# Expert layer: which accumulating writes wait for which, by a table column built on chip

## The edit

A third column of the table is computed beside the other two: for pair number p it is 32 (`ADDED`) where p is the first pair of an expert, or lies beyond the last expert, and 0 elsewhere. It is turned and copied into `newe`. The one semaphore `added` becomes four, one for each pair of the `eo` ring. GpSimd reads pair p's value into a register and adds it to the counts that it waits for: with 32 it waits until the three pairs before p have landed, with 0 only until those four places further back have, which VectorE has already waited for. Behind every wait stands an addition of one element per partition into an unused tile `start`. VectorE's wait for `added` ahead of `zw` is dropped, and its wait ahead of `eo` names the slot's semaphore.

```diff
--- before.py
+++ after.py
@@ -1263,6 +1263,7 @@
     place(nc, m, "ewHL", [P, NE, 2, NW], F32R, m.work)
     for e, at in enumerate((112, 120, 80, 88, 96, 104, 112, 128)):
         place(nc, m, f"ew{e}", [P, NW], F32, m.work + at * KB)
+    m["newe"] = m.ids2
     place(nc, m, "tabi", [1, 2 * P], I32, m.work + 170 * KB + 256)
     place(nc, m, "zr", [P, RING, ZW], F32, m.work + 156 * KB)
     place(nc, m, "b2r", [P, NE, D], F32, 16 * KB)
@@ -1276,6 +1277,8 @@
 
 
 RING = 8
+
+ADDED = 32
 
 
 def load_rows(sp, m, sem, z_rows, pair, rep, half):
@@ -1329,7 +1332,7 @@
                             ("rtmp", [PAIRS, NE], F32), ("rmax", [PAIRS, 1], F32), ("base_i", [NE], I32),
                             ("lmax", [PAIRS, 1], F32), ("prob", [PAIRS, NE], F32), ("psum_", [PAIRS, 1], F32), ("tok_i", [PAIRS], I32),
                             ("tokf", [PAIRS], F32), ("lanei", [1], I32), ("lanef", [1], F32), ("gap", [NE], F32),
-                            ("past", [NE], F32), ("sum1", [1], F32), ("tab", [2], F32), ("tiles", [NE], F32), ("upto", [NE], F32),
+                            ("past", [NE], F32), ("sum1", [1], F32), ("tab", [3], F32), ("tiles", [NE], F32), ("upto", [NE], F32),
                             ("base_f", [NE], F32), ("pad_i", [NE], I32)):
         place(nc, m, name, [P] + shape, dt, at)
         at += max(32, 4 * shape[0] * (shape[1] if len(shape) > 1 else 1))
@@ -1514,7 +1517,7 @@
                 last.then_inc(sem.t3_mm, 1)
             segments(pe, CUTS, body)
             pe.wait_ge(sem.tab_done, 1)
-            for i in range(2):
+            for i in range(3):
                 last = nc.tensor.transpose(ps_e[0:1, 0, ts(i, P)], m.tab[:, i:i + 1], m.ident[:])
             last.then_inc(sem.tab_mm, 1)
             pe.wait_ge(sem.x4_sum, 2 * NC)
@@ -1663,6 +1666,7 @@
                         result(c - 1, rep - 1, half)
                     dve.wait_ge(sem.tab_mm, 1)
                     nc.vector.tensor_copy(m.tabi[:], ps_e[0:1, 0, 0:2 * P]).then_inc(sem.tab_done, 1)
+                    nc.vector.tensor_copy(m.newe[0:1, :], ps_e[0:1, 0, 2 * P:2 * P + BATCH]).then_inc(sem.tab_done, 1)
 
             n = [0]
 
@@ -1758,10 +1762,15 @@
                 late(nc.vector.tensor_copy(m.upto[:], m.tiles[:]))
                 for e in range(1, NE):
                     late(nc.vector.tensor_tensor(m.upto[:, e:e + 1], m.upto[:, e:e + 1], m.upto[:, e - 1:e], ALU.add))
+
+                late(nc.vector.tensor_scalar(m.past[:], m.upto[:], m.lanef[:], float(ADDED), ALU.is_equal, ALU.mult))
+                late(nc.vector.tensor_reduce(m.tab[:, 2:3], m.past[:], AX.X, ALU.add))
                 late(nc.vector.tensor_scalar(m.gap[:], m.tiles[:], -float(DUO), float(REGION), ALU.mult, ALU.add))
                 late(nc.vector.tensor_scalar(m.past[:], m.upto[:], m.lanef[:], None, ALU.is_le))
                 late(nc.vector.tensor_reduce(m.sum1[:], m.past[:], AX.X, ALU.add))
                 late(nc.vector.tensor_scalar(m.tab[:, 0:1], m.sum1[:], float(NE - 1), None, ALU.min))
+
+                late(nc.vector.scalar_tensor_tensor(m.tab[:, 2:3], m.past[:, NE - 1:NE], float(ADDED), m.tab[:, 2:3], ALU.mult, ALU.max))
                 late(nc.vector.tensor_tensor(m.past[:], m.past[:], m.gap[:], ALU.mult))
                 late(nc.vector.tensor_reduce(m.sum1[:], m.past[:], AX.X, ALU.add))
                 nc.vector.scalar_tensor_tensor(m.tab[:, 1:2], m.lanef[:], float(DUO), m.sum1[:], ALU.mult, ALU.add)\
@@ -1841,6 +1850,7 @@
 
     place(nc, m, "zw", [P, KEPT, 2, 2], F32, m.small)
     place(nc, m, "b1c", [P, 2, KS], F32, m.small + 256)
+    place(nc, m, "start", [P, HALF * NDUO], F32, m.small + 512)
     exL = (m.exL0, m.exL1)
     b1 = m.biases[:, ROWS["eb1"]:ROWS["eb1"] + NE * KS].rearrange("p (e k) -> p e k", k=KS)
 
@@ -1852,6 +1862,7 @@
 
         def __init__(self, s, u, first):
             self.p, self.rep = TURN * s + u, TURN * first + u
+            self.turn = TURN // HALF * s + (u - 1) // HALF
             self.next = TURN // HALF * s + (u + 1) // HALF + 1
 
     def steps(eng, body, cuts=CUTS):
@@ -1878,13 +1889,24 @@
             for e in range(2, NE):
                 load_expert(pool, m, d, e, sem.ew_loaded[e])
             pool.wait_ge(sem.x4_stored, 16 * NC)
-            for t in range(NSLOT):
-                if t % 2 == 0 and t >= 2:
-                    pool.wait_ge(sem.added, 16 * t)
-                pool.wait_ge(sem.eo_out, t + 1)
-                pool.indirect_dma_start(out, bass.IndirectOffsetOnAxis(ap=m.zw[:, t // 2 % KEPT, t % 2, 1:2].bitcast(I32), axis=0),
-                                        m.eo[:, t % RING], None, compute_op=ALU.add).then_inc(sem.added, 16)
-            pool.wait_ge(sem.added, 16 * NSLOT)
+
+
+            for p in range(NDUO):
+                if p > HALF:
+                    new = pool.value_load(m.newe[0:1, p:p + 1], min_val=0, max_val=ADDED)
+                for n, q in enumerate(range(max(0, p - HALF + 1), p), HALF * p):
+                    if q < HALF:
+                        pool.wait_ge(sem.added[q], ADDED)
+                    else:
+                        pool.wait_ge(sem.added[q % HALF], new + ADDED * (q // HALF))
+                    pool.tensor_tensor(m.start[:, n:n + 1], m.magic[:], m.magic[:], ALU.add)
+                for half in range(2):
+                    t = 2 * p + half
+                    pool.wait_ge(sem.eo_out, t + 1)
+                    pool.indirect_dma_start(out, bass.IndirectOffsetOnAxis(ap=m.zw[:, p % KEPT, half, 1:2].bitcast(I32), axis=0),
+                                            m.eo[:, t % RING], None, compute_op=ALU.add).then_inc(sem.added[p % HALF], ADDED // 2)
+            for p in range(NDUO - HALF, NDUO):
+                pool.wait_ge(sem.added[p % HALF], ADDED * (p // HALF + 1))
 
         @block.tensor
         def _(pe):
@@ -2006,8 +2028,6 @@
                 first = 2 * rep % RING
                 for half in range(2):
                     dve.wait_ge(sem.zr_loaded[first + half], 16 * loads)
-                if rep >= KEPT:
-                    dve.wait_ge(sem.added, 32 * (q - KEPT + 1))
                 nc.vector.tensor_copy(m.zw[:, rep % KEPT, :, 0:1], m.zr[:, first:first + 2, WEIGHT:WEIGHT + 1]).then_inc(sem.zw_kept, 1)
                 nc.vector.tensor_copy(m.zw[:, rep % KEPT, :, 1:2].bitcast(I32), m.zr[:, first:first + 2, TOKEN:TOKEN + 1].bitcast(I32))\
                   .then_inc(sem.zw_kept, 1)
@@ -2025,12 +2045,12 @@
                     nc.vector.tensor_tensor(exL[rep % 2][:, part], ps_h[:, rep % 2, part], m.exH[:, rep % 2, part].bitcast(F32), ALU.subtract)\
                       .then_inc(sem.ex_low, 1)
 
-            def result(p, rep):
+            def result(p, rep, turn):
                 e = dve.value_load(m.tabi[0:1, ds(p, 1)], min_val=0, max_val=NE - 1)
                 if rep == 0:
                     dve.wait_ge(sem.eb_loaded, 16)
                 if rep >= HALF:
-                    dve.wait_ge(sem.added, 32 * (p - HALF + 1))
+                    dve.wait_ge(sem.added[rep % HALF], ADDED * turn)
                 for half in range(2):
                     dve.wait_ge(sem.et_act, 2 * p + half + 1)
                     nc.vector.scalar_tensor_tensor(m.eo[:, (2 * rep + half) % RING], m.b2r[:, ds(e, 1)].rearrange("p o n -> p (o n)"),
@@ -2048,7 +2068,7 @@
                 if rep < NDUO:
                     hidden(p, rep)
                 if within(rep - 1, 0, NDUO):
-                    result(p - 1, rep - 1)
+                    result(p - 1, rep - 1, at.turn)
             standing(0, 0)
             turned(0, 0, 1)
             steps(dve, body)
@@ -2065,7 +2085,7 @@
 sh_mm before_done ye_act r_mm zt_mm rt_step hot_done rank_mm e_mm sh_low s2_mm t3_mm raw_placed raw_odd
 x3_high we_placed z_done z_high iota_done rank_const rt_exp xt_mm xt_act x4_stored rt_late tab_done tab_mm pad_done padded
 ew_high we_loaded pad_at ew_low eb_loaded zx_mm zx_high zx_low zw_kept w1_copied b1_copied eh_mm ex_act ex_low
-eo_mm et_act eo_out added""".split()
+eo_mm et_act eo_out""".split()
 
 
 
@@ -2107,7 +2127,7 @@
     layer0(nc, m, d, sem)
     layer1(nc, m, d, sem)
     retire(nc, sem)
-    acquire(nc, sem, L2_SEMS + L3_SEMS, (("cw2_loaded", BPC), ("w3_loaded", 2), ("zr_loaded", 8), ("ew_loaded", 8)))
+    acquire(nc, sem, L2_SEMS + L3_SEMS, (("cw2_loaded", BPC), ("w3_loaded", 2), ("zr_loaded", 8), ("ew_loaded", 8), ("added", 4)))
     layer2(nc, m, d, sem)
     z_rows = nc.dram_tensor("z_rows", (SPARE + NE * DUO, ZW), F32).ap()
     layer3_shared(nc, m, d, sem, z_rows, out)
```

## The program it belongs to

```python
flat = hidden.reshape(T, d)
router_probs = jax.nn.softmax(flat @ router_w + router_b, axis=-1)
topk_probs, topk_idx = jax.lax.top_k(router_probs, TOP_K)
weights = jnp.zeros_like(router_probs).at[jnp.arange(T)[:, None], topk_idx].add(topk_probs)
...
h1 = jax.nn.gelu(jnp.einsum('td,edh->teh', flat, rw1) + rb1[None], approximate=False)
expert_out = jnp.einsum('teh,ehd->ted', h1, rw2) + rb2[None]
mixed = jnp.einsum('ted,te->td', expert_out, weights)
return (shared_out + mixed).reshape(b, s, d)
```

## Where the time went without the edit

| what | before |
|---|---|
| median of 3 runs | 1413.26 us (1411.81 to 1414.11) |
| profiled execution: its time / its span | 1412.13 us / 1410.2 us |
| busy share PE, DVE, ACT, POOL | 84%, 54%, 50%, 32% |
| expert stage | from about 1138 us to the end |
| indirect writes `out<-eo,zw` (GpSimd) | 78, busy 133.6 us, idle ahead of them 121.4 us, of which 96.3 us ended by a landing |

### One profiled run, no edit

One profiled execution on the slowest core, in us unless ns is written; L12 is line 12 of the kernel. 1 busy time (PEld: TensorE's weight loads), 2 busy tenths in 40 slices (PEclk: granted clock), 3 DMA queues, 4 the chain that ended last, 5 costly groups with the idle time before them and its releaser, 6 DMA issues. The chain is left out here.

```text
span 1410.2 us, 22400 instructions
## 1 busy us (share of the span) xinstructions
PE 1182.8 (84%) x6575; PEld 866.0 (61%) x6584; DVE 764.2 (54%) x1485; ACT 702.9 (50%) x1384; POOL 448.2 (32%) x406
## 2 busy tenths in 40 slices
PE   3679998364976754999999899999999669999993
PEld 2533333121444532878877677777777569999993
DVE  2424447797988855443433134333433569777771
ACT  2324444473976541543542345543444368677762
POOL 2200000485337655100000222233332244555554
PEclk9999999686989886999999999999999879999997
DMA  6000000100001005123120400111113984455543
GB/s 202 1 0 1 0 1 1 59 1 0 0 1 59 1 0 179 61 90 89 59 59 0 83 23 20 36 45 45 45 54 116 276 279 82 81 87 87 86 63 39
DMA packets 79344, 85.05 MB, mean 60 GB/s; under 512 B 15405, under 2 KB 72229, under 8 KB 79141
## 3 DMA queue, kind: packets, MB, share of 16 engines
q1 hardware_dynamic: 56610, 52.08, 13.1%
q0 software_dynamic: 16608, 27.08, 9.5%
q10 hardware_dynamic: 6050, 4.99, 1.1%
HBM read 52.79 MB, written 31.33 MB: 60 GB/s over the span
## 5 line engine op out<-in xcount | busy, mean ns | idle before, releaser
L1885 POOL DMA_INDIRECT out<-eo,zw x78 | 133.6, 1713 | 121.4 <-DMA out<-eo,zw 96.3
L74 PE MATMUL ex_h<-zxH,w1c 128*128 128x256 f32 x624 | 123.8, 291 | 3.1 <-DVE w1c L2002 1.6
L1482 PE MATMUL l_e<-w2F,h3a 128*64 128x256 f32 x1024 | 115.8, 381 | 0.7 <-issue 0.7
L74 PE MATMUL ex_o<-ewHL,exH 128*128 x624 | 114.0, 283 | 0.0
L74 PEld LDWEIGHTS ex_h<-zxH,w1c 128*128 128x128 f32 x624 | 101.5, 194 | 4.9 <-DVE w1c L2002 3.0
L1137 ACT ACTIVATE h2H__5095<-l_h,biases 128x512 fp32r<-128x512 f32 x64 | 44.1, 690 | 112.8 <-PE l_h L74 108.5
L74 PEld LDWEIGHTS ex_o<-ewHL,exH 128*128 128x128 f32 x624 | 97.3, 192 | 0.0
L1799 POOL COPY w2F<-we 128x512 f32 x64 | 38.6, 618 | 178.5 <-PE l_e L1482 166.2
L1482 PEld LDWEIGHTS l_e<-w2F,h3a 128*64 128x64 f32 x1024 | 71.8, 137 | 38.0 <-issue 2.6
L416 PE MATMUL l_h<-Y,cnw 128*128 128x512 f32 x192 | 90.5, 615 | 4.1 <-PEq L303 4.1
L1026 PE MATMUL l_o<-gH,w_out 128*128 128x512 f32 x128 | 60.3, 471 | 37.0 <-POOL gL L967 36.9
(11 more groups left out here) (317 smaller groups left out, 3125.0 us busy)
## 6 DMA issues: line engine op xcount, KB each, us to landing
cw<-in_c_w SPq DMA_DIRECT2D x64, 256.0 KB, 3.0
zr<-z_rows SPq DMA_DIRECT2D x78, 129.0 KB, 2.1
z_rows<-pad SPq DMA_DIRECT2D x32, 258.0 KB, 5.9
ew<-in_ew POOLq DMA_DIRECT2D x12, 512.0 KB, 10.9
X<-in_xT SPq DMA_DIRECT2D x8, 512.0 KB, 11.1
out<-xt ACTq DMA_DIRECT2D x8, 512.0 KB
cw<-in_c_wT SPq DMA_DIRECT2D x8, 256.0 KB, 6.8
raw_w<-in_f_w SPq DMA_DIRECT2D x2, 1024.0 KB, 6.5
```

The source lines that it names most:

```text
L74: last = nc.tensor.matmul(out, weights[a], data[b], start=start and n == 0, stop=stop and n == len(PARTS) - 1)
L1482: last = nc.tensor.matmul(ps_e[ts(b % 2, SEQ), q % 2, 0:D], m.h3a[:, k, ts(b, SEQ)], w2[q % 2][:, k, columns(b)], start=k == 0, stop=k == ...
L1885: pool.indirect_dma_start(out, bass.IndirectOffsetOnAxis(ap=m.zw[:, t // 2 % KEPT, t % 2, 1:2].bitcast(I32), axis=0), m.eo[:, t % RING], N ...
```

## Forecast, written ahead of the run

TensorE was taken to set the expert stage's pace and GpSimd's lag behind it the end. Caught up, the tail gains 8.6 us less 0.4 for added instructions: 1413.3 - 8.2 = 1405.1 us, range 1402.3 to 1410.0.

## Timing with the edit

Change in run time: -0.4%.

| | before | after |
|---|---|---|
| median of 16 runs, taken together | 1415.68 us (1408.82 to 1421.06) | 1409.69 us (1408.0 to 1414.2) |
| profiled execution: its time / its span | 1412.13 / 1410.2 us | 1409.49 / 1407.6 us |
| GpSimd idle ahead of indirect writes or additions until a landing | 96.3 us, 36 times | 31.2 us, 13 times |

The ratio after to before is 0.996, 95% interval 0.9945 to 0.9975: about 5.6 us less. That is 3.5 to 7.8 us by the interval. The fastest run of the kernel before (1408.82 us) was faster than most runs of the changed one, and the kernel before spreads over 12 us where the changed one spreads over 6. The two profiled executions differ by only 2.6 us of span.

A forecast was written before the change was run, and what follows sets the result against it.

The forecast's parts named there:

- GpSimd's backlog behind it: Expert stage: GpSimd's accumulating writes run behind TensorE; the span closes 8.4 us after the last issue, so the backlog sets the end.
- the size of the backlog: End of the expert stage: last result written at 1388.42, its write issued at 1401.77; catching up was to save 8.6 us.
- GpSimd's 5.8 us a pair: Expert stage before: 3.4 us of two issues plus 2.4 us of landing wait, against TensorE's 6.15 us a pair.
- GpSimd's costs: Expert stage: register load, three waits and three additions cost 1 us; an unwaited pair takes about 4.7, gaining 1.4 on TensorE.
- some 20 freed pairs: Expert stage: some 20 of 39 pairs need no landing wait, which clears more than a lag of 9 us.
- The last pairs: End of the expert stage: probably spare pairs past the last expert, still waiting; the last issues at 1391.3 and 1393.2.
- The estimated 0.4 us for the added instructions: GpSimd at the tail: 0.4 us given back from the 8.6 us gain for the added instructions.
- The new table column: Table computation on VectorE: the column falls where VectorE waits for other things and costs nothing that shows.
- The feared slow end: GpSimd, expert stage: additions cost over 2.5 us, pairs over 6.2, full ring stalls TensorE: about 1422 us; slower 0.07.

## Looking back

### Why the prediction was right in its mechanism and too large in its size

**What gained is what was forecast.** The forecast was that TensorE sets the pace, that GpSimd's backlog behind it sets the end, and that pairs of one expert would drain this backlog once they stop waiting for landings. The backlog is measured here as the lag: from the start of the VectorE operation that makes a pair's second half to the start of GpSimd's write of it. In the trace after, the last lag is 5.13 us, where it was 13.35 us. With the same instructions but every pair made to wait again, the ratio to the kernel before was 0.9995 (0.9977 to 1.0013), against 0.9961 (0.9944 to 0.9977) for the changed kernel in the same comparison. So the cause of the gain is the skipped waits of GpSimd for the landings of earlier pairs' writes.

**The step that failed: the size of the backlog.** The forecast took the last lag of the one profiled execution, 13.35 us, for the kernel's own and got 8.2 us of gain, a ratio of 0.9942 and a time of 1405.1 us. Measured were 1409.69 us and a ratio of 0.996 (0.9945 to 0.9975), and 0.9961 in another comparison: about 5.6 us. The rest of the miss in the time is the starting point: the kernel before had a median of 1415.68 us over 16 runs, and the forecast set out from 1413.3, the median of three. The unchanged kernel, profiled a second time, had 7.39 us in the place of 13.35, with its last result at nearly the same time (1388.08 against 1388.42). So one execution has 2.2 us to win and another 8.2. If nothing else differs, a mean gain of 5.6 means a mean lag near 10.8 us before, an estimate from the ratio and the 5.2 us after; the two profiles and that of the kernel with only the table column added (13.58 us) have a mean of 11.4. The kernel with every pair made to wait again had 14.65 us in its one profile and was not measurably slower than the kernel before, so the mean stays an estimate. Only three runs of the kernel before were at hand (1411.81 to 1414.11), which hid its spread: 16 runs spread over 12 us before and over 6 after. Of those 16, eight lie from 1408.82 to 1414.11 us and eight from 1417.25 to 1421.06; whether the backlog makes these two groups is not shown, as no run of the slower group was profiled.

**What sets the backlog.** It arises in the first fifteen pairs or fewer and then, in the two profiles of the kernel before, stayed near 11.1 and near 4.9 us, one TensorE pair (6.2 us) apart. The forecast said that GpSimd's 5.8 us a pair hardly beats TensorE's 6.15, so the lag hardly shrinks. It shrank by less still: 0.7 us from pair 17 to pair 37, where these two numbers give 7, since many pairs took GpSimd more than 5.8 us. One reason is seen in the trace: the issue of a write that begins while VectorE's 1.23 us weight copy runs ends 1.42 us after the copy (an issue at 1308.04 took 1.91 us instead of 1.55). With the copy cut short from pair 8 on, only 4 of 78 issues were over 1.8 us long instead of 21 and 17, the lag fell from 5.0 to 2.4 us, and the ratio was 0.9981 (0.9969 to 0.9994). It fell by 0.09 us a pair only, and with every pair made to wait again in the changed kernel a lag of 11.1 to 12.1 us lasted although only 3 issues were over 1.8 us. With the pairs from pair 12 on made to wait again, the lag climbed from 1.7 us at pair 11 to 5.1 at pair 16 and stayed near there; the last one was 8.66 us and the ratio 0.998 (0.9968 to 0.9992), about half the gain. So the stretched issues are one part; what else keeps GpSimd near TensorE's pace is not settled, nor why an execution takes one level or the other.

The Trainium skill, page "SBUF — State Buffer", section "Who interferes with whom", says that a VectorE operation in a two-port mode and GpSimd exclude each other from a shared port pair for the whole instruction; that would apply here if the copy runs in such a mode. The issues that began within the copy agree with it (they ended 2.65 us after the copy's start, again and again); of issues that began ahead of the copy some took 1.55 us and some up to 2.75, which the traces leave unexplained.

**GpSimd's costs were near the forecast.** A pair that does not wait for a landing and has its results at hand was put at 4.7 us. In the changed kernel's profile one took 5.1 us (first issues at 1197.39 and 1202.47; its additions ran 2.06 us, beside a weight copy) and one 4.1 us (1208.54 and 1212.65). The timeline of GpSimd in the kernel after at the second:

```profile
1208.54 1.55 POOL L1906 DMA_INDIRECT out<-eo,zw  x1
1210.40 1.54 POOL L1906 DMA_INDIRECT out<-eo,zw  x1 [0.31 <-issue]
1211.42 1.07 POOL L1902 TENSOR_TENSOR start<-magic 128x1 f32<-128x1 f32 x3
1212.65 2.17 POOL L1906 DMA_INDIRECT out<-eo,zw  x1 [0.16 <-issue]
```

The three additions begin while the second issue still runs (1210.40 + 1.54 = 1211.94), so most of their time is hidden; an issue here took 2.17 us. The backlog was gone by pair 9 (1.7 us of lag). GpSimd stood idle until a landing 13 times instead of 36, 23 fewer where some 20 freed pairs were forecast. The last pairs still wait, as forecast: the last issue came 5.13 us after the last result, where the forecast had 1393.2 - 1388.42 = 4.8. The estimated 0.4 us for the added instructions is within this.

**The new table column cost nothing that shows, as forecast.** With the column alone in the kernel before, the ratio was 1.0 (0.998 to 1.0019), which leaves room for 2.8 us either way. The 5.4 us by which the expert stage of the changed kernel's profiled execution started later (TensorE's first turn of rows at 1143.24 instead of 1137.88) are no effect of the change: another execution of the changed kernel had its first turn at 1136.51, with a span of 1400.2 us. The first turn follows the landing of the padding rows, which SyncE writes to the scratch array, by 19.1 to 19.8 us in all eight profiles, and in the two profiles of the changed kernel this landing was at 1123 and at 1117 us. This is also why the two profiled spans show a gain of 2.6 us: 8.2 less at the tail, 5.4 more at the start, 0.5 more behind the last issue, 0.2 less between.

**The feared slow end did not come.** The forecast named one way to a slower kernel: the added instructions cost GpSimd over 2.5 us a pair, it falls behind, and the full ring stalls TensorE. GpSimd did not fall behind, and TensorE was busy 40.00 of 40.00 us in the window from 1320 us, as before.

### What to carry to other kernels

A queue that runs behind the bottleneck costs its lag once, at the end; what a change of it is worth is the lag now minus the lag then, and the lag has to be read in more than one execution, since two engines of nearly the same pace can stand at a different lag in each: 7.4 and 13.4 us in two executions of one kernel. An engine whose own work takes 5.8 us in a period of 6.2 need not catch up: here it gained 0.7 us in 20 periods, in part because it often met another engine's long operation. When two profiles differ by less than the runs of one kernel spread, split the spans into start, middle and tail before a cause is named: here a gain of 8.2 us and a loss of 5.4 us that the change did not cause stood in the same pair of traces.

### What the runs showed of the hardware

- An accumulating indirect write of 128 rows of 1 KB takes GpSimd 1.55 us to issue when nothing stretches it, and lands 3.8 to 3.9 us after the start of its issue in the median (3.5 at least). In the first profile of the kernel before the longest took 7.7 us, while from 1260 to 1390 us none took over 5.3.
- An issue that begins while a 1.23 us VectorE copy runs ends 2.65 us after the copy's start, with few exceptions: 24 and 22 such issues in the two profiles of the kernel before ended 2.64 to 2.70 us after it.
- A one-element-per-partition addition on GpSimd took from 0.18 to 1.78 us (median 0.45), and can begin while the issue of an indirect write is still shown as running.
- The 24 padding writes of 258 KB that the table of the next free rows releases, with a weight load behind them, took 33.6 us from the first issue to the last landing in the first profile (1085.02 to 1118.65) and 37.5 us in that of the changed kernel (1085.95 to 1123.43), with the same work up to there but for the table's few instructions; in six further profiles the landings were complete between 1115.35 and 1119.84.
- From the last issue to the end of the span it was 8.4 to 8.7 us in four profiles with one semaphore for the landings, and 8.8 to 9.0 us in four with four of them.
